# A graph-transformer layer on eight cores: packed bias columns, another order in the V stage, W1's first low parts behind the last pow, two sub-tiles turned by TensorE

## The chip, the cores and the metric

The kernel runs on the 8 cores of one Trainium2 chip. Each core does one eighth of the batch on its own; they exchange nothing. The time is the device time of the slowest core in microseconds (us). Five engines of a core matter: TensorE (PE in the profile), VectorE (DVE), ScalarE (ACT), GpSimd (POOL) and SyncE (SP), which issues most transfers.

## The reference

One pre-norm transformer layer over 128 graphs of 64 nodes and 512 features, in float32:

```python
nx = layernorm(x, ln1_g, ln1_b)
q, k, v = (nx @ W + b for W, b in ((Wq, bq), (Wk, bk), (Wv, bv)))      # 8 heads of 64
scores = where(adj, q @ k.T / sqrt(64), -1e9)                          # 64 x 64 per graph and head
x = x + softmax(scores) @ v @ Wo + bo
x = x + gelu(layernorm(x, ln2_g, ln2_b) @ W1 + b1) @ W2 + b2           # exact gelu, 512 -> 2048 -> 512
```

## The kernel before, in words

A core holds 16 graphs, 1024 rows. They are 8 sub-tiles of 128 rows (`SUBS`), in two tiles of 4 (`TILES`, `SL`). The layernorms are numbered through: 0 to 7 are the first of sub-tiles 0 to 7, 8 to 15 the second. So "sub-tile 12" is the second layernorm of sub-tile 4.

Every large product is made of three float32r products (`three`, L823 to L828): operands are cut into a high part (rounded, by ScalarE's `cut_hi` or `out_zT`) and a low part (the rest, by `cut_lo` on GpSimd or VectorE, and `lo_zT` on VectorE), and hi x lo, hi x hi and lo x hi are added up in PSUM. A weight comes in chunks of 128 rows; a chunk can be used when both parts are there. V, Q and K have 4 chunks each.

A layernorm goes through the engines: VectorE `row_stats` and `mean_and_variance`, GpSimd `norm_power` (a pow of one column), VectorE `centre` and `normalise`, then the rows `z` (two buffers) are turned: by TensorE (`turn`, L892, four transposes into PSUM) or, from sub-tile 12 on, by VectorE (`turn`, L647, sixteen 32x128 transposes into SBUF). ScalarE and VectorE cut the turned rows into parts.

The program of each engine is an order written out by hand, with semaphores between the engines.

- *V stage.* TensorE warms up with products of the identity (`warm_up`, L992) around `spread_ln1` (L986, one-row products that lay ln1_g and ln1_b over the partitions in PSUM), turns sub-tile 0 and then makes V of sub-tiles 0 to 3 (`first_v`, L880, twelve products each), with the turn of the next sub-tile after the sixth product. Then come Q and K of tile 0.
- *Tile 1 and attention of tile 0.* V, Q and K units of tile 1 stand between the attention steps of tile 0. Each attention step ends in `project_out` (ps_x), `residual` and the second layernorm, whose rows TensorE turns.
- *MLP.* `hidden(q)` makes a 128-feature slice of the hidden layer (ps_unit), `cut_h` on VectorE splits it after the gelu into two buffers, `down(q)` adds it to the output sums. `cut_h(q)` waits for `down(q - 2)`. For tile 0, eight hidden slices are made ahead, between the attention steps of tile 1; the loop then does `down(q)` and `hidden(8 + q)` in turn, then the last downs without a hidden between them. VectorE splits and normalises the sub-tiles 12 to 15 beside it.

SyncE's queue brings x, weights and rows in the order of its issues; ScalarE's brings ln1_g, ln1_b and the three bias columns.

Of the kernel before, what the change touches and what calls it, by code (L numbers as in the profile page):

```python
# [26 lines left out]
P = 128  # L27
# [17 lines left out]
WARM_UP = (9, 8, 5)  # L45
# [9 lines left out]
def build_program():  # L55
# [10 lines left out]
    bq, bk = arg("bq", [P, KC]), arg("bk", [P, KC])  # L66
    b1 = arg("b1", [P, FC])
# [15 lines left out]
    with ctx:  # L83
# [8 lines left out]
        bq_col = keep("bq_col", [P, KC])  # L92
        bk_col = keep("bk_col", [P, KC])
        b1_col = keep("b1_col", [P, FC])
# [147 lines left out]
        DVE_CHUNKS = (V_CHUNK + 1, Q_CHUNK + KC - 1)  # L242
# [8 lines left out]
        def turned_by_vector(m):  # L251

            return m >= SUBS + SL
# [5 lines left out]
        def turned(m):  # L259

            if turned_by_vector(m):
                return zT_rows[:, m % SL, :, :]
            return ps_zT_other if m < SUBS and m % 2 else ps_zT[:, :, :]
# [12 lines left out]
        def _(sp):  # L276
# [16 lines left out]
            load_wv(0)  # L293
            load_wv(1)
            load_x(1)
            load_wv(2)
            load_wv(3)
# [4 lines left out]
            for c in range(KC):  # L302
                load_square(wk, Wk, wk_loaded, c)
            for n in range(SL, SUBS):
# [38 lines left out]
        def _(pool):  # L343
# [34 lines left out]
            norm_power(0)  # L378
            norm_power(1)
            cut_lo(V_CHUNK)  # L380
            cut_lo(V_CHUNK + 2)
            cut_lo(V_CHUNK + 3)
# [25 lines left out]
            norm_power(SUBS + 2)  # L408
            cut_lo(W1_CHUNK)
# [3 lines left out]
            norm_power(SUBS + 3)  # L413
# [18 lines left out]
        def _(act):  # L432
# [70 lines left out]
            for col, dst in ((bq, bq_col), (bk, bk_col), (b1, b1_col)):  # L503
                act.dma_start(dst[:, :], col).then_inc(cols_loaded, 16)
            act.wait_ge(consts_set, 2)
            act.activation(table_probe[:, :], neg_half[:, :], ACT.Copy)
            cut_hi(V_CHUNK)
            out_zT(0)
            for c in range(1, KC):
                cut_hi(V_CHUNK + c)  # L510
# [11 lines left out]
            act.wait_ge(cols_loaded, 16 * 3)  # L522
# [77 lines left out]
        def _(dve):  # L600
# [38 lines left out]
            def turn(m):  # L639

                dve.wait_ge(z_ready, m + 1)
                if m >= SUBS:
                    dve.wait_ge(zT_ready, m - SUBS + 1)
# [82 lines left out]
            mean_and_variance(0)  # L726
            centre(0)
            normalise(0)
            row_stats(1)
            mean_and_variance(1)  # L730
            lo_zT(0)
            centre(1)
            cut_lo(V_CHUNK + 1)
            normalise(1)
            row_stats(2)
            mean_and_variance(2)
            lo_zT(1)
            centre(2)
            normalise(2)
            row_stats(3)  # L740
            mean_and_variance(3)
            lo_zT(2)
            centre(3)
            normalise(3)
            dve.wait_ge(cols_loaded, 16 * 3)
# [18 lines left out]
            for n in range(SL):  # L764
# [6 lines left out]
                else:  # L771
                    lo_zT(SUBS + n - 1)
# [308 lines left out]
```

## Time and profile before

| | us |
|---|---|
| median of 3 runs (lowest, highest) | 313.94 (312.22, 314.09) |
| the profiled execution: time | 314.01 |
| its span, slowest core (all cores) | 312.5 (308.0 to 312.5) |
| TensorE busy | 301.3 |
| VectorE, GpSimd, ScalarE busy | 161.8, 107.0, 93.0 |

The span runs from the first to the last instruction of a core. A busy engine is one that executes; waits and issues of transfers are not counted. A timeline's number in brackets is the idle time before a group and what ended it.

### The profile page before, as it was taken

What the parts mean: (1) busy time and instruction counts of PE and PEld (TensorE: products, weight loads), DVE (VectorE), ACT (ScalarE), POOL (GpSimd) and SP (SyncE); (2) the same over time, 40 slices, a digit from 0 to 9 for tenths busy, and PEclk for the clock granted to TensorE, in tenths of its full rate; (3) what the DMA queues carried; (4) which work ended last, traced back from release to release, by engine and by line L of the source; (5) the groups of instructions that cost most, each with busy time, mean ns of one, the idle gap of its engine ahead of it and who ended that gap; (6) DMA issues with size and microseconds to landing.
All of it is one profiled execution on the core that took longest, in us unless ns stands there. A gap on an engine that the chain in (4) does not pass through costs nothing.

```text
span 312.5 us, 5147 instructions; the slowest of 8 cores (308.0 to 312.5 us)
## 1 busy us (share of the span) xinstructions
PE 301.3 (96%) x1792; PEld 245.4 (79%) x1792; DVE 161.8 (52%) x308; ACT 93.0 (30%) x163; POOL 107.0 (34%) x94
## 2 busy tenths in 40 slices
PE   7979999999999999999999999999999999999994
PEld 5857788887876778777888888878888888888883
DVE  1585761446687553665589998964431212112123
ACT  2226435332345235556752213300101010100100
POOL 1345875893013516669099322700000000000000
PEclk9999999999999999999999999999999999999999
DMA  6999500000220095013290000000020000000003
GB/s 142 313 261 215 99 0 3 0 2 2 83 54 0 4 272 164 3 23 114 73 259 6 0 3 0 1 0 2 24 111 3 0 0 0 2 0 0 2 0 135
DMA packets 10302, 18.57 MB, mean 59 GB/s; under 512 B 1314, under 2 KB 1442, under 8 KB 10276
## 3 DMA queue, kind: packets, MB, share of 16 engines
q1 hardware_dynamic: 9840, 18.22, 20.7%
q8 instruction: 15, 0.25, 0.4%
q14 instruction: 11, 0.09, 0.1%
q10 hardware_dynamic: 436, 0.02, 0.1%
HBM read 16.14 MB, written 2.10 MB: 58 GB/s over the span
## 4 chain that ended last, share of the span: by engine, by line
PE 87%; DVE 6%; issue 4%; POOL 1%; ACT 1%; DVEq 0%; ACTq 0%; POOLq 0%
PE ps_unit L826 15%; PE ps_unit L828 14%; PE ps_unit L827 14%; PE ps_o L828 4%; PE ps_o L827 4%; PE ps_o L826 4%; PE ps_x L826 3%; PE ps_s L906 3%; PE ps_unit L992 3%; PE ps_x L828 2%; PE ps_x L827 2%; PE ps_s L826 2%; PE ps_s L828 2%; PE ps_pT L828 2%; PE ps_s L827 2%
## 5 line engine op out<-in xcount | busy, mean ns | idle before, releaser
L360 POOL TENSOR_TENSOR w_lo<-w_raw,w_hi 128x512 fp32r<-128x512 f32 x32 | 43.2, 1371 | 28.5 <-ACT w_hi L437 28.5
L497 ACT ACTIVATE h<-ps_unit,b_col 128x512 f32<-128x512 f32 x24 | 16.5, 687 | 116.5 <-PE ps_unit L828 116.5
L826 PE MATMUL ps_unit<-yT_lo,w_hi 128*128 128x512 f32 x128 | 50.5, 394 | 0.1
L712 DVE CAST h_hi<-h 128x512 fp32r<-128x512 f32 x32 | 14.8, 461 | 68.0 <-PE ps_o L828 67.9
L827 PE MATMUL ps_unit<-yT_hi,w_hi 128*128 128x512 f32 x128 | 49.9, 390 | 0.0
L828 PE MATMUL ps_unit<-yT_hi,w_lo 128*128 128x512 f32 x128 | 49.9, 390 | 0.0
L354 POOL TENSOR_TENSOR rstd<-var_eps,neg_half 128x1 f32<-128x1 f32 x16 | 11.4, 714 | 51.2 <-DVE var_eps L614 51.0
L826 PEld LDWEIGHTS ps_unit<-yT_lo,w_hi 128*128 128x128 f32 x128 | 24.0, 188 | 5.3 <-issue 0.2
L828 PEld LDWEIGHTS ps_unit<-yT_hi,w_lo 128*128 128x128 f32 x128 | 24.0, 188 | 5.1
L827 PEld LDWEIGHTS ps_unit<-yT_hi,w_hi 128*128 128x128 f32 x128 | 24.0, 188 | 4.8
L714 DVE TENSOR_TENSOR h_lo<-h,h_hi 128x512 fp32r<-128x512 f32 x32 | 24.9, 777 | 3.3
L826 PE MATMUL ps_o<-w_lo,h_hi 128*128 128x512 f32 x64 | 24.9, 389 | 0.0
L828 PE MATMUL ps_o<-w_hi,h_lo 128*128 128x512 f32 x64 | 24.9, 389 | 0.0
L827 PE MATMUL ps_o<-w_hi,h_hi 128*128 128x512 f32 x64 | 24.9, 389 | 0.0
L647 DVE STREAM_TRANSPOSE zT_rows<-z 32x128 f32<-32x128 f32 x64 | 19.4, 303 | 0.8
L437 ACT ACTIVATE w_hi<-w_raw 128x512 fp32r<-128x512 f32 x32 | 18.7, 622 | 0.0
L827 PEld LDWEIGHTS ps_o<-w_hi,h_hi 128*128 128x128 f32 x64 | 12.0, 188 | 2.5
L826 PEld LDWEIGHTS ps_o<-w_lo,h_hi 128*128 128x128 f32 x64 | 12.0, 188 | 2.5
L828 PEld LDWEIGHTS ps_o<-w_hi,h_lo 128*128 128x128 f32 x64 | 12.0, 188 | 2.5
L826 PE MATMUL ps_x<-wo_lo,oT_hi 128*128 128x512 f32 x32 | 13.1, 408 | 0.3 <-DVE oT_lo L690 0.3
L607 DVE BATCH_NORM_STATS2 stats<-rows 128x6 f32<-128x512 f32 x16 | 11.0, 690 | 4.5 <-DMA rows<-x 4.1
L826 PE MATMUL ps_unit<-zT_lo,wk_hi 128*128 128x512 f32 x32 | 13.2, 411 | 0.0
(119 smaller groups left out, 587.7 us busy)
## 6 DMA issues: line engine op xcount, KB each, us to landing
w_raw<-W SPq DMA_DIRECT2D x16, 256.0 KB, 6.3
w_raw<-W SPq DMA_DIRECT2D x4, 1024.0 KB, 6.7
rows<-x SPq DMA_DIRECT2D x8, 256.0 KB, 9.7
out<-rows SPq DMA_DIRECT2D x8, 256.0 KB, 2.2
wv_raw<-Wv SPq DMA_DIRECT2D x4, 256.0 KB, 8.0
wq_raw<-Wq SPq DMA_DIRECT2D x4, 256.0 KB, 8.6
wk_raw<-Wk SPq DMA_DIRECT2D x4, 256.0 KB, 9.3
wo_raw<-Wo SPq DMA_DIRECT2D x1, 1024.0 KB, 12.8
```

What stands on the lines that cost most here:

```text
L354: pool.tensor_tensor(rstd[:, m, :], var_eps[:, m, :], neg_half[:, :], ALU.pow).then_inc(rstd_ready, 1)
L360: pool.tensor_tensor(lo, raw, hi.bitcast(FP32), ALU.subtract).then_inc(w_ready_pool, 1)
L437: act.activation(hi, raw, ACT.Copy).then_inc(w_hi_ready, 1)
L497: act.activation(h[:, q % RING, :], ps_unit[q % 2][:, :], ACT.Gelu, bias=b1_col[:, q % FC:q % FC + 1])\
L607: dve.bn_stats(stats[:, m, :], rows[:, m % SUBS, :]).then_inc(stats_ready, 1)
L647: ins = dve.transpose(zT_rows[b:b + 32, m % SL, :, a:a + 32], source[a:a + 32, :, b:b + 32])
L712: dve.tensor_copy(h_hi[:, q % 2, :], h[:, q % RING, :]).then_inc(h_hi_ready, 1)
L714: dve.tensor_tensor(h_lo[:, q % 2, :], h[:, q % RING, :], h_hi[:, q % 2, :].bitcast(FP32), ALU.subtract)\
L826: pe.matmul(ps, lhs_hi, rhs_lo, start=start, stop=False)
L827: pe.matmul(ps, lhs_hi, rhs_hi, start=False, stop=False)
L828: return pe.matmul(ps, lhs_lo, rhs_hi, start=False, stop=stop)
L906: ins = pe.matmul(ps_s[part, hp, g, :], qT[i][part, hp, tokens], kT[i][part, hp, tokens], start=True, stop=True)
```

## The change

It has five parts. The three bias columns become one input of 24 columns, loaded by SyncE behind Wk's chunks. In the V stage, x's second sub-tile is loaded ahead of Wv; VectorE takes the statistics of sub-tile 1 before it centres sub-tile 0, normalises 1 before it takes the low part of 0, and takes over V's fourth chunk instead of its second; ScalarE cuts three V chunks ahead of the first turned rows; GpSimd does the second pow behind the first low part; TensorE's warm-up is 4, 3 and 2 products instead of 9, 8 and 5. In tile 0's second layernorm, GpSimd's pow of sub-tile 11 comes before the first four W1 low parts, TensorE projects out ahead of the turn of sub-tile 10, and VectorE takes that one's low part later. Sub-tiles 12 and 13 are turned by TensorE, behind `hidden(9)` and `hidden(11)`.

```diff
-WARM_UP = (9, 8, 5)
+WARM_UP = (4, 3, 2)
...
-        DVE_CHUNKS = (V_CHUNK + 1, Q_CHUNK + KC - 1)
+        DVE_CHUNKS = (V_CHUNK + KC - 1, Q_CHUNK + KC - 1)
...
-            return m >= SUBS + SL
+            return m >= SUBS + SL + 2
...
-            return ps_zT_other if m < SUBS and m % 2 else ps_zT[:, :, :]
+            return ps_zT_other if m % 2 and not SUBS <= m < SUBS + SL else ps_zT[:, :, :]
...
             load_x(0)
-            load_wv(0)
-            load_wv(1)
             load_x(1)
-            load_wv(2)
-            load_wv(3)
+            for c in range(KC):
+                load_wv(c)
...
+            sp.dma_start(cols_sb[:, :], cols).then_inc(cols_loaded, 16)
             for n in range(SL, SUBS):
                 load_x(n)
...
             norm_power(0)
+            cut_lo(V_CHUNK)
             norm_power(1)
-            cut_lo(V_CHUNK)
+            cut_lo(V_CHUNK + 1)
             cut_lo(V_CHUNK + 2)
-            cut_lo(V_CHUNK + 3)
...
             norm_power(SUBS + 2)
+            norm_power(SUBS + 3)
             cut_lo(W1_CHUNK)
...
-            norm_power(SUBS + 3)
             add_bv(SUBS - 1)
...
-            for col, dst in ((bq, bq_col), (bk, bk_col), (b1, b1_col)):
-                act.dma_start(dst[:, :], col).then_inc(cols_loaded, 16)
...
-            cut_hi(V_CHUNK)
+            for c in range(KC - 1):
+                cut_hi(V_CHUNK + c)
             out_zT(0)
-            for c in range(1, KC):
-                cut_hi(V_CHUNK + c)
+            cut_hi(V_CHUNK + KC - 1)
             out_zT(1)
...
                 dve.wait_ge(z_ready, m + 1)
-                if m >= SUBS:
-                    dve.wait_ge(zT_ready, m - SUBS + 1)
+                dve.wait_ge(zT_done, m)
...
             row_stats(0)
             mean_and_variance(0)
+            row_stats(1)
             centre(0)
             normalise(0)
-            row_stats(1)
             mean_and_variance(1)
+            centre(1)
+            normalise(1)
             lo_zT(0)
-            centre(1)
-            cut_lo(V_CHUNK + 1)
-            normalise(1)
+            cut_lo(V_CHUNK + KC - 1)
             row_stats(2)
             mean_and_variance(2)
+            centre(2)
             lo_zT(1)
-            centre(2)
             normalise(2)
             row_stats(3)
             mean_and_variance(3)
+            centre(3)
             lo_zT(2)
-            centre(3)
             normalise(3)
...
-                else:
-                    lo_zT(SUBS + n - 1)
...
-                if 0 < n < SL - 1:
+                if n:
                     lo_zT(SUBS + n - 1)
...
-                turn(SUBS + SL + t)
+                if turned_by_vector(SUBS + SL + t):
+                    turn(SUBS + SL + t)
...
                 if m >= SUBS:
-                    pe.wait_ge(zT_ready, m)
+                    pe.wait_ge(zT_ready, min(m, SUBS + SL))
...
+                if m == SUBS + SL + 1:
+                    pe.wait_ge(x1_ready, SUBS)
...
+            project_out(SL - 1)
             turn(SUBS + SL - 2)
-            project_out(SL - 1)
             unit(1, UNITS - 2)
...
                 hidden(STASH + q)
+                if q in (1, 3):
+                    turn(SUBS + SL + q // 2)
```

The order of instructions shows three places. The first is ScalarE at the start of its program, where `wv` are V's chunks and `ps_zT`, `ps_x` the turned rows of sub-tiles 0 and 1. Before:

```order
L504 DMA bq_col<-bq 128x4
L504 DMA bk_col<-bk 128x4
L504 DMA b_col<-b 128x16
L506 ACTIVATE table_probe<-neg_half 128x1
L437 ACTIVATE wv_hi<-wv_raw 128x512
L447 ACTIVATE zT_hi<-ps_zT 128x4x128
L437 ACTIVATE wv_hi<-wv_raw 128x512 x3
L447 ACTIVATE zT_hi<-ps_x 128x4x128
```

And after the change:

```order
L498 DMA ln_rows<-ln_g 1x512
L499 DMA ln_rows<-ln_b 1x512
L501 ACTIVATE table_probe<-neg_half 128x1
L434 ACTIVATE wv_hi<-wv_raw 128x512 x3
L444 ACTIVATE zT_hi<-ps_zT 128x4x128
L434 ACTIVATE wv_hi<-wv_raw 128x512
L444 ACTIVATE zT_hi<-ps_x 128x4x128
```

The three bias loads are gone from this queue, and two more chunks are cut ahead of the first turned rows.

The second place is GpSimd between tile 0's second layernorms and the MLP: `rstd` is a pow, `w_0_lo` to `w_3_lo` are W1's low parts. Before:

```order
L371 TENSOR_TENSOR rows<-rows,bo_row 128x512 x8
L366 TENSOR_TENSOR v_64<-v_64,bv_row 128x512 x3
L354 TENSOR_TENSOR rstd<-var_eps,neg_half 128x1 x3
L360 TENSOR_TENSOR w_0_lo<-w_0_raw,w_0_hi 128x512 x4
L354 TENSOR_TENSOR rstd<-var_eps,neg_half 128x1
L366 TENSOR_TENSOR v_64<-v_64,bv_row 128x512
```

After:

```order
L368 TENSOR_TENSOR rows<-rows,bo_row 128x512 x8
L363 TENSOR_TENSOR v_64<-v_64,bv_row 128x512 x3
L351 TENSOR_TENSOR rstd<-var_eps,neg_half 128x1 x4
L357 TENSOR_TENSOR w_0_lo<-w_0_raw,w_0_hi 128x512 x4
L363 TENSOR_TENSOR v_64<-v_64,bv_row 128x512
```

The last of four pows, which waits for sub-tile 11's statistics, now stands ahead of the four low parts.

The third place is TensorE in the MLP of tile 0, after the change, between the end of `hidden(9)` and the start of `down(2)`:

```order
L819 MATMUL ps_unit<-yT_lo,w_2_hi 128x512
L820 MATMUL ps_unit<-yT_hi,w_2_hi 128x512
L821 MATMUL ps_unit<-yT_hi,w_2_lo 128x512
L887 MATMUL ps_zT<-ident,z 128x128 x4
L819 MATMUL ps_s<-w_2_lo,h_hi 128x512
L820 MATMUL ps_s<-w_2_hi,h_hi 128x512
```

The four transposes are new; before, the down-projection followed the hidden slice directly.

## Rows read from the trace of the kernel before

**Rows 1.** Page of the profile: span, busy time by engine, chain by engine, ScalarE's queue.

```profile
span 312.5 us, 5147 instructions; the slowest of 8 cores (308.0 to 312.5 us)
...
PE 301.3 (96%) x1792; PEld 245.4 (79%) x1792; DVE 161.8 (52%) x308; ACT 93.0 (30%) x163; POOL 107.0 (34%) x94
...
q10 hardware_dynamic: 436, 0.02, 0.1%
...
PE 87%; DVE 6%; issue 4%; POOL 1%; ACT 1%; DVEq 0%; ACTq 0%; POOLq 0%
```

**Rows 2.** Windows: stretch, its length, busy us (instructions) by engine, clock, DMA share, GB/s.

```profile
0.00:31.50 31.50, 27.00 (x118) 21.49 (x118) 15.93 (x31) 11.13 (x20) 11.52 (x18) 1.00 0.88 232
21.31:25.26 3.95, 3.40 (x16) 2.57 (x17) 2.86 (x7) 1.20 (x2) 0.55 (x1) 1.00 0.91 245
154.00:192.00 38.00, 38.00 (x170) 31.46 (x169) 34.39 (x80) 12.81 (x23) 21.00 (x17) 1.00 0.21 56
```

**Rows 3.** Timeline of TensorE, start: start, length, instruction, count, idle before.

```profile
2.09 4.18 PE L992 MATMUL ps_unit<-ident 128*128 128x128 f32 x18 [2.09 <-POOL ident L348]
6.20 2.08 PE L986 MATMUL ps_o<-ln_rows,ones 1*128 1x512 f32 x4
...
11.78 1.06 PE L892 MATMUL ps_zT<-ident,z 128*128 128x128 f32 x4
12.63 1.96 PE L992 MATMUL ps_unit<-ident 128*128 128x128 f32 x10
14.35 1.36 PE L880 MATMUL ps_unit<-wv_hi,zT_hi 128*128 128x512 f32 x4
...
25.26 0.63 PE L892 MATMUL ps_x<-ident,z 128*128 128x128 f32 x4 [0.55 <-DVE z L636]
```

**Rows 4.** Timeline of all engines, first high part of z, and the end of V.

```profile
12.94 0.60 ACT L447 ACTIVATE zT_hi<-ps_zT 128x512 fp32r<-128x512 f32 x1 [7.62 <-PE ps_zT L892]
...
27.25 4.25 POOL L360 TENSOR_TENSOR wq_lo<-wq_raw,wq_hi 128x512 fp32r<-128x512 f32 x3 [4.35 <-ACT wq_hi L437]
...
31.64 0.47 PE L826 MATMUL ps_unit<-zT_lo,wq_hi 128*128 128x512 f32 x1 [0.26 <-POOL wq_lo L360]
```

**Rows 5.** Transfer issues at 2.9 us: SyncE's fifth, with its time to landing.

```profile
wv_raw<-Wv SPq DMA_DIRECT2D x1, 256.0 KB, 9.3
```

**Rows 6.** Timeline of TensorE in core 6: warm-up, V's first wait, turn 3.

```profile
2.08 3.67 PE L992 MATMUL ps_unit<-ident 128*128 128x128 f32 x18 [2.08 <-POOL ident L348]
...
6.73 2.05 PE L992 MATMUL ps_unit<-ident 128*128 128x128 f32 x16
...
12.41 0.47 PE L880 MATMUL ps_unit<-wv_hi,zT_hi 128*128 128x512 f32 x1 [1.21 <-ACT wv_hi L437]
...
21.93 0.63 PE L892 MATMUL ps_x<-ident,z 128*128 128x128 f32 x4 [0.56 <-DVE z L636]
```

**Rows 7.** Timelines of GpSimd, VectorE and TensorE around sub-tiles 10 and 11.

```profile
99.70 5.48 POOL L360 TENSOR_TENSOR w_lo<-w_raw,w_hi 128x512 fp32r<-128x512 f32 x4
107.82 1.03 POOL L354 TENSOR_TENSOR rstd<-var_eps,neg_half 128x1 f32<-128x1 f32 x1 [2.64 <-DVE var_eps L614]
...
99.84 1.70 DVE L636 SCALAR_TENSOR_TENSOR z<-z,rstd,b_row 128x512 f32<-128x512 f32 x1
101.46 0.74 DVE L690 TENSOR_TENSOR oT_lo<-ps_o,oT_hi 128x256 fp32r<-128x256 f32 x2
...
108.95 0.75 DVE L636 SCALAR_TENSOR_TENSOR z<-z,rstd,b_row 128x512 f32<-128x512 f32 x1 [0.51 <-POOL rstd L354]
...
101.80 0.63 PE L892 MATMUL ps_zT<-ident,z 128*128 128x128 f32 x4 [0.99 <-DVE z L636]
```

**Rows 8.** Timelines of VectorE and TensorE at VectorE's last turn.

```profile
197.72 5.05 DVE L647 STREAM_TRANSPOSE zT_rows<-z 32x128 f32<-32x128 f32 x16
...
204.29 0.47 PE L826 MATMUL ps_s<-w_lo,h_hi 128*128 128x512 f32 x1 [0.60 <-DVE h_lo L714]
```

**Rows 9.** Chain of waits: a turn inside TensorE's stream (start, us).

```profile
44.14 0.44 PE ps_zT L892 x4
```

More of the change, by code:

```diff
@@ L65, in build_program @@
     W1, W2 = arg("W1", [DIM, FF]), arg("W2", [FF, DIM])
-    bq, bk = arg("bq", [P, KC]), arg("bk", [P, KC])
-    b1 = arg("b1", [P, FC])
+    cols = arg("cols", [P, 2 * KC + FC])
     bv, bo, b2 = (arg(n, [DIM]) for n in ("bv", "bo", "b2"))
@@ L91, in build_program @@
         ident = keep("ident", [P, P])
-        bq_col = keep("bq_col", [P, KC])
-        bk_col = keep("bk_col", [P, KC])
-        b1_col = keep("b1_col", [P, FC])
+        cols_sb = keep("cols_sb", [P, 2 * KC + FC])
+        bq_col, bk_col, b1_col = cols_sb[:, 0:KC], cols_sb[:, KC:2 * KC], cols_sb[:, 2 * KC:]
         neg_half = keep("neg_half", [P, 1])
@@ L521, in _ @@
             out_unit(0, 3)
-            act.wait_ge(cols_loaded, 16 * 3)
+            act.wait_ge(cols_loaded, 16)
             act.wait_ge(bq_scaled, 1)
@@ L741, in _ @@
             mean_and_variance(3)
+            centre(3)
             lo_zT(2)
-            centre(3)
             normalise(3)
-            dve.wait_ge(cols_loaded, 16 * 3)
+            dve.wait_ge(cols_loaded, 16)
             dve.tensor_scalar(bq_col[:, :], bq_col[:, :], QSCALE, None, ALU.mult).then_inc(bq_scaled, 1)
@@ L1068 @@
                                                             "W1", "W2", "bv", "bo", "b2")}
-    for n in ("bq", "bk", "b1"):
-        repeated[n] = np.ascontiguousarray(given[n].reshape(-1, P).T)
+    repeated["cols"] = np.ascontiguousarray(np.concatenate([given[n].reshape(-1, P) for n in ("bq", "bk", "b1")]).T)
     in_maps = []
```

## The prediction

> **What bounds the kernel now.** I read the page first, then windows by stage, and last the timelines of the few stretches where TensorE is not full. The page says that TensorE is the bound: it is busy 96% of the span, and 87% of the chain that ended last lies on it [rows 1]. So a change pays only where TensorE idles, and whatever it adds to TensorE's queue is paid in full. The cores end between 308.0 and 312.5 us [rows 1], and the slowest, core 3, is the one read here. The windows show where the slack is: 4.5 us of the first 31.5, none in 154 to 192 [rows 2]. Time is the profiled execution's own: 314.0 us, of which 312.5 us are span, and 1.5 us lie around it; the median of the runs, 313.94, is the same, so I add changes of the span to 314.0. One per cent, 3.1 us, is about what a measurement of this kernel can tell from no change.
>
> **The V stage, before.** In core 3 TensorE warms up with identity products until 6.2, spreads ln1 over the partitions (6.2 to 8.2), warms up again until 11.78, and only then turns sub-tile 0 [rows 3]. ScalarE has its high part at 13.54 [rows 4]. The V products start at 14.35 [rows 3], wait in their middle for sub-tile 1, and from then on a sub-tile takes 3.95 us, of which TensorE is busy 3.4 [rows 2]. The turn of sub-tile 3 starts at 25.26 [rows 3]; GpSimd's three Wq low parts follow it (27.25 to 31.50), and TensorE waits for the last until 31.64 [rows 4]. From there it is full up to 101, so the time of turn 3 sets the end: what it gains, the kernel gains.
>
> **Part 1, the V stage after, at TensorE's full rate.** VectorE now takes both first sub-tiles before it waits. ScalarE must however cut three V chunks before the high part of sub-tile 0, and GpSimd's second pow stands behind the first low part.
> - The loads decide the start. The third V chunk is the fifth load of its queue before and after. It landed 9.3 us after its issue at 2.9, thus at 12.2 [rows 5]. Cutting it (0.62) and sub-tile 0's high part (0.60) with gaps of 0.2 give 13.6 for the first V product, against 14.35. The three bias loads leave the start of the queue. All 436 packets of ScalarE's queue took 0.1% of the span's DMA time [rows 1], which bounds their worth from below at nearly nothing; from above a landing one place earlier is about 1 us. I take 0.
> - Turn 1 no longer waits (its rows are ready at about 12). VectorE goes on from 14.2 with the low part of V chunk 3 (1.1), statistics and centring of sub-tile 2 (2.5 with gaps), low part 1 (0.7) and the normalisation (0.8), giving turn 2 at 19.0 to 19.3. TensorE's 3.4 us a sub-tile then bind, and turn 3 is at 22.4 to 22.7. That is 2.6 to 2.9 us earlier, if TensorE runs at its full rate; I use 2.9, as VectorE's gaps are the first to shrink.
>
> **Part 2, the shorter warm-up.** In core 3 an identity pass took 0.21 us to start after the one before (18 in 4.18 us, at turn 0 four in 1.06), and at turn 3 0.11 (four in 0.63); the last ten of the warm-up, 1.96 us instead of 2.34, hold the change, at about 13.9 [rows 3]. The windows call the granted clock 1.00 all along [rows 2], but by this spacing the engine ran at the lower of its two levels, 1.2 GHz, until then. In core 6 the rise came within the first 18 passes (3.67 us instead of 4.18), at about 5, and its next 16 took 2.05 us [rows 6]. So before the rise the engine had done 3.0 us of full products in core 6, and in core 3 5.7 us since the one-row products ended at 8.2. After the change there are 4, 3 and 2 warm-up products instead of 9, 8 and 5, and between about 10 and 13.6 TensorE has nothing. The V products then begin at the lower level. With a rise 3.0 to 5.7 us after the start, half of that stretch is lost: 1.5 to 2.9 us, of which the wait for sub-tile 2 (0.5) hides a part. Turn 3 then comes at 23.4 to 24.8, a gain of 0.5 to 1.9. The slowest of eight cores counts, so I take 1.2.
> The Trainium skill (TensorE: Matmul & The Clock Gate, Part 1, "What's actually happening") says that "the default state is throttled, and activity releases the throttle", which speaks against cutting warm-up work. The trace agrees, with 0.213 and 0.111 us a pass. By that rule the gain is the 1.2, without it 2.9.
>
> **Part 3, the last two sub-tiles of tile 0.** TensorE waited 0.99 us for the rows of sub-tile 10 and turned them at 101.80. The normalisation took 1.70 us, as the first W1 low part ran on GpSimd beside it from 99.70 [rows 7]. Now GpSimd waits there, the normalisation should take 0.75 as that of sub-tile 11 does at 108.95 [rows 7], and the output projection goes first. It needs the attention's low parts, which follow the normalisation on VectorE: with 0.95 saved, 101.46 becomes 100.5, they end at 101.25, and the projection starts at about 101.5 instead of the turn at 101.80. With the turn now dense (0.44 instead of 0.63) that is 0.5 us. But the four W1 low parts (5.48 us) now start with the end of the last pow (107.82 + 1.03 = 108.85 before, about 107.75 after), and meet the normalisation of sub-tile 11. If it takes 1.70 again, its rows come at 109.6, and TensorE, at the same place at 109.55, waits 0.3. Both ends: 0 to 0.5; I take 0.3, since the same pair of instructions collided at 99.84. The low parts end at 113.2, and the first hidden unit needs the fourth at about 114.2: covered, with 1 us. GpSimd has nothing but one bias addition there until 119.
> The Trainium skill (SBUF — State Buffer, "SBUF: two separate sides") calls the port that VectorE and GpSimd share an exclusive lock, held for the whole instruction. The 1.70 us agree. By it part 3 is worth 0.2 to 0.3; without it 0.5.
>
> **Part 4, sub-tiles 12 and 13 turned by TensorE.** Two turns come into a stretch where TensorE is busy 38.00 of 38.00 us [rows 2]. Four passes cost 0.44 us in such a stream, as at 44.14 [rows 9], so 0.88; with a start-up gap each (0.06) 1.0 is the upper end. They are paid in full: 0.9. Their rows are ready 1 us before and need no wait. VectorE loses two blocks of 5.05 us, which were hidden. The one stall, TensorE's 0.60 (0.76 with the drain) before 204.29, comes after VectorE's last turn, 197.72 to 202.77, behind which the next split of h stands [rows 8]. That turn (sub-tile 15) stays on VectorE, and it stands behind a split that waits for a down-projection of TensorE. So the earlier relief cannot reach it, and the stall stays.
>
> The packed bias load lands with the Wk chunks before it, at about 21.5; VectorE wants it behind turn 3's rows, at 23 or later: no cost. Later order is unchanged.
>
> **Sum.** -1.2 - 0.3 + 0.9 = -0.6: 313.4 us. Its own range, from the ends above: 314.0 - 1.9 - 0.5 + 0.9 = 312.5 to 314.0 - 0.5 + 1.0 = 314.5.
>
> **Rivals.**
> 1. *TensorE is at its full rate when V starts, or rises at once.* For it: core 6 had risen before its V products, and an idle gap of 1.21 us at 12.41 left its passes fast; its turn 3, at 21.93, came 3.3 us before core 3's [rows 6]. Against: it needed more warm-up than the new kernel has. 314.0 - 2.9 - 0.3 + 0.9 = 311.7. Loads one place earlier (1 us) would make it 310.7. Chance 0.2.
> 2. *Slower: the lower level lasts.* For it: in core 3 the rise came 11.8 us after the first product [rows 3]. Each us of the lower level from 13.6 on costs half a us. A rise after more than 4.3 us gives less than my forecast, after more than 5.5 the parts 1 and 3 no longer pay part 4, and the kernel is slower than 314.0. If it lasted up to turn 3, the V stage would take 6.0 + 6.0 + 2.6 us (twelve products at twice 0.23 with a turn of 0.85, twice, and six), turn 3 comes at 28.2, and the time is 314.0 + 2.9 - 0.3 + 0.9 = 317.5; with a rise after 8.5 us it is 315.5. Against: the V products are dense, and no core needed over 5.7 us behind the one-row products. Chance 0.16.
> 3. *The stall at 204 goes too*, if the last split is not behind turn 15. The order speaks against it. 313.4 - 0.8 = 312.6. Chance 0.07.
> 4. *Nothing moves in V*, as the loads come later in the new order: 314.0 - 0.3 + 0.9 = 314.6. Chance 0.07. The forecast has the other 0.5.
>
> **Numbers.** Forecast 313.4. The range is 311.0 to 315.8: it takes in rival 1 without its earliest loads and rival 2 up to a rise after 9 us. Faster by over 1% (under 310.8) needs rival 1 with early loads: 0.07. Slower by over 1% (over 317.1) is the far end of rival 2: 0.04. Within 1%: 0.89.
>
> **What would show it.** The spacing of the first V passes: 0.23 us or 0.43, and where it changes. The start of turn 3 in the slowest core: 23.4 to 24.8 (forecast), 22.5 (rival 1), over 25.3 (rival 2). The third V chunk's cut at 12.2 as the last thing before the high part. The normalisations of sub-tiles 10 and 11 at 0.75 and 1.70. Two rows of 0.44 us between 165 and 180 with no wait before them. A wait of 0.6 before the down-projection that follows VectorE's last turn. I am wrong if V starts well before 13 in the slowest core, if the turns cost more than 0.5 us each, or if GpSimd's W1 parts make the hidden units wait.

## The result, and the profile after

The changed kernel takes 311.54 us (median of 20 runs, 310.77 to 312.95), the kernel before 312.99 in as many runs beside it (310.44 to 314.09). The ratio is 0.9956, 95% interval 0.9941 to 0.9972: 1.4 us or 0.44% less. By the bound of 1% that is no change; the interval says that it is a small gain. The forecast was 313.4 within 311.0 to 315.8, and 0.89 for "within 1%". In some executions the cores of a die were granted a lower clock and the time was longer: ratios, intervals and counts of core spans leave those out, medians do not. The profiled execution took 312.66 us; its slowest core is core 4, with a span of 311.1, and the other seven end between 308.4 and 309.0.

The page of the changed kernel (compare [rows 1]):

```profile
span 311.1 us, 5078 instructions; the slowest of 8 cores (308.4 to 311.1 us)
...
PE 299.8 (96%) x1774; PEld 243.0 (78%) x1774; DVE 155.1 (50%) x276; ACT 93.0 (30%) x163; POOL 106.6 (34%) x94
...
q10 hardware_dynamic: 4, 0.00, 0.0%
...
PE 88%; DVE 4%; issue 3%; DMA 2%; ACT 1%; POOL 1%; SPq 0%; DVEq 0%; ACTq 0%; POOLq 0%
```

TensorE is the bound as before. ScalarE's queue has lost 432 packets. The transfers, which had no share of the chain, now have 2%: TensorE's start hangs on a load.

**The start.** The timeline of TensorE in core 4 (start, length, instruction, count, idle before it and what ended that), to be read beside [rows 3]:

```profile
2.08 2.04 PE L987 MATMUL ps_unit<-ident 128*128 128x128 f32 x8 [2.08 <-POOL ident L345]
4.05 2.08 PE L981 MATMUL ps_o<-ln_rows,ones 1*128 1x512 f32 x4
6.06 1.65 PE L987 MATMUL ps_unit<-ident 128*128 128x128 f32 x6
8.07 1.09 PE L887 MATMUL ps_zT<-ident,z 128*128 128x128 f32 x4 [0.36 <-DVE z L631]
8.95 1.06 PE L987 MATMUL ps_unit<-ident 128*128 128x128 f32 x4
12.14 2.04 PE L873 MATMUL ps_unit<-wv_hi,zT_hi 128*128 128x512 f32 x4 [2.13 <-ACT zT_hi L444]
...
16.54 1.77 PE L873 MATMUL ps_unit<-wv_lo,zT_hi 128*128 128x512 f32 x4
18.15 1.08 PE L873 MATMUL ps_unit<-wv_hi,zT_hi 128*128 128x512 f32 x4
...
22.95 0.63 PE L887 MATMUL ps_x<-ident,z 128*128 128x128 f32 x4
```

Sub-tile 0 is turned at 8.07 in place of 11.78. Four V passes of 512 columns take 2.04 us at 12.14, still 1.77 at 16.54, and 1.08 at 18.15. In the single records they start 0.43 us apart up to 17.82 and 0.23 from 18.15 on, the first 6.0 us behind the first V product. So this core made all of sub-tile 0's V at the lower clock level; in the seven others the first product at the higher rate comes 0.3 to 4.3 us behind. Turn 3 is 2.3 us earlier than in [rows 3] all the same, with no wait before it. In core 3 the first V product is at 10.27 and turn 3 at 19.59; over the eight cores the mean of turn 3 goes from 24.6 to 20.3. Core 4 is the exception, for its loads. What SyncE's fifth load, the third V chunk issued at 2.9, took to its landing, in core 4 and then in core 3 (before: 9.3, [rows 5]):

```profile
wv_raw<-Wv SPq DMA_DIRECT2D x1, 256.0 KB, 7.8
```
```profile
wv_raw<-Wv SPq DMA_DIRECT2D x1, 256.0 KB, 5.6
```

That load landed at 11.0 in the mean of the cores before (9.8 to 12.2) and at 9.1 after (8.5 to 10.7).

**Sub-tiles 10 and 11.** Timelines of VectorE, GpSimd and TensorE in core 4, beside [rows 7]:

```profile
97.71 0.74 DVE L631 SCALAR_TENSOR_TENSOR z<-z,rstd,b_row 128x512 f32<-128x512 f32 x1
...
105.89 1.70 DVE L631 SCALAR_TENSOR_TENSOR z<-z,rstd,b_row 128x512 f32<-128x512 f32 x1
...
105.75 5.46 POOL L357 TENSOR_TENSOR w_lo<-w_raw,w_hi 128x512 fp32r<-128x512 f32 x4
...
99.38 0.47 PE L819 MATMUL ps_x<-wo_lo,oT_hi 128*128 128x512 f32 x1 [0.70 <-DVE oT_lo L684]
...
102.22 0.60 PE L887 MATMUL ps_zT<-ident,z 128*128 128x128 f32 x4
...
107.84 0.63 PE L887 MATMUL ps_zT<-ident,z 128*128 128x128 f32 x4 [0.21 <-DVE z L631]
```

The collision with GpSimd's W1 low parts (1.70 in place of 0.74) has moved from sub-tile 10 to 11, as forecast. From turn 9 to the first product of the hidden units it is 16.27 us, before 16.34.

**The down projection.** The two new turns, and then VectorE, GpSimd and TensorE around VectorE's last turn, beside [rows 8]:

```profile
163.23 0.60 PE L887 MATMUL ps_zT<-ident,z 128*128 128x128 f32 x4
...
174.60 0.60 PE L887 MATMUL ps_x<-ident,z 128*128 128x128 f32 x4
...
194.41 1.50 DVE L706 CAST h_hi<-h 128x512 fp32r<-128x512 f32 x1 [1.50 <-PE ps_o L821]
196.01 1.59 DVE L708 TENSOR_TENSOR h_lo<-h,h_hi 128x512 fp32r<-128x512 f32 x1
197.52 5.04 DVE L641 STREAM_TRANSPOSE zT_rows<-z 32x128 f32<-32x128 f32 x16
...
193.09 1.29 POOL L357 TENSOR_TENSOR w_lo<-w_raw,w_hi 128x512 fp32r<-128x512 f32 x1 [4.15 <-ACT w_hi L434]
194.33 5.67 POOL L373 TENSOR_TENSOR rows<-rows,b_row 128x512 f32<-128x512 f32 x4
...
204.08 0.47 PE L819 MATMUL ps_s<-w_lo,h_hi 128*128 128x512 f32 x1 [1.62 <-DVE h_lo L708]
```

The turns have no wait before them. But TensorE's one wait here is 1.62 us, in all eight cores (1.61 or 1.62), where it was 0.60. Below, the "stretch" is the time from the first product of the down projection (that is at 152.35 here) to its last, which each core's records give: 152.97 us before (152.93 to 152.98 over the cores), 154.97 after (154.94 to 154.99). It is so steady that 0.1 us can be read from it, while the start differs by 1 us and more from core to core.

**The last microseconds.** What follows the last product, up to the end of the span, takes 3.7 to 4.9 us before and 3.8 to 5.1 after, different from core to core, with means of 4.4 and 4.5. It is 4.93 in core 3 before and 3.79 in core 4 after. So the 1.4 us between the spans of the two slowest cores are 2.2 from the start of the stretch (154.57 and 152.35), 2.0 lost in it, and 1.1 that belong to no part of the change.

### The profile page after: what moved, and what is told of

It reads as the page before. It is cut to its first block, busy times and chain, and to the rows that moved or that the text cites. A ratio compares the mean times of both kernels' runs of the same rounds, so it can differ in the third digit from the quotient of the medians.

```text
span 311.1 us, 5078 instructions; the slowest of 8 cores (308.4 to 311.1 us)
## 1 busy us (share of the span) xinstructions
PE 299.8 (96%) x1774; PEld 243.0 (78%) x1774; DVE 155.1 (50%) x276; ACT 93.0 (30%) x163; POOL 106.6 (34%) x94
## 4 chain that ended last, share of the span: by engine, by line
PE 88%; DVE 4%; issue 3%; DMA 2%; ACT 1%; POOL 1%; SPq 0%; DVEq 0%; ACTq 0%; POOLq 0%
PE ps_unit L819 15%; PE ps_unit L821 14%; PE ps_unit L820 14%; PE ps_o L819 4%; PE ps_o L821 4%; PE ps_o L820 4%; PE ps_unit L873 3%; PE ps_x L819 3%; PE ps_s L901 3%; DMA wv_raw<-Wv 2%; PE ps_x L821 2%; PE ps_x L820 2%; PE ps_s L819 2%; PE ps_pT L819 2%; PE ps_s L821 2%
## 5 line engine op out<-in xcount | busy, mean ns | idle before, releaser
L706 DVE CAST h_hi<-h 128x512 fp32r<-128x512 f32 x32 | 16.4, 513 | 76.4 <-PE ps_o L821 76.4
L494 ACT ACTIVATE h<-ps_unit,cols_sb 128x512 f32<-128x512 f32 x24 | 16.5, 687 | 117.5 <-PE ps_unit L821 112.8
L708 DVE TENSOR_TENSOR h_lo<-h,h_hi 128x512 fp32r<-128x512 f32 x32 | 24.8, 776 | 3.7 <-DVE h_hi L706 0.5
L819 PE MATMUL ps_s<-w_lo,h_hi 128*128 128x512 f32 x32 | 12.7, 397 | 1.6 <-DVE h_lo L708 1.6
L819 PE MATMUL ps_x<-wo_lo,oT_hi 128*128 128x512 f32 x32 | 13.1, 409 | 1.1 <-DVE oT_lo L684 1.1
```

Of the source, the lines that this page charges most:

```text
L494: act.activation(h[:, q % RING, :], ps_unit[q % 2][:, :], ACT.Gelu, bias=b1_col[:, q % FC:q % FC + 1])\
L706: dve.tensor_copy(h_hi[:, q % 2, :], h[:, q % RING, :]).then_inc(h_hi_ready, 1)
L708: dve.tensor_tensor(h_lo[:, q % 2, :], h[:, q % RING, :], h_hi[:, q % 2, :].bitcast(FP32), ALU.subtract)\
L819: pe.matmul(ps, lhs_hi, rhs_lo, start=start, stop=False)
```

## The experiments

**Theory.** (1) The start gained from three things together: the loads, the short warm-up and the new orders. (2) The two turns cost what was forecast, but the relief of VectorE lets GpSimd run ahead, and its four b2 additions then take the port that VectorE needs for the split of h(9). **Rivals:** one of the three at the start did all of it; the longer wait has nothing to do with GpSimd. "Q start" below is the start of the Q stage's second group of products (third part), mean over the cores of the profiled execution: 31.73 before, 27.40 after, and 27.2 to 27.8 in the six other runs with the same start.

**1. The bias loads back at the start.**

```diff
-            sp.dma_start(cols_sb[:, :], cols).then_inc(cols_loaded, 16)
+            for col, dst in ((bq, bq_col), (bk, bk_col), (b1, b1_col)):
+                act.dma_start(dst[:, :], col).then_inc(cols_loaded, 16)
```

> The changed kernel with the three bias loads back at the start on ScalarE's queue. Theory A (the small loads held up the large ones): the third V chunk lands about 1.9 us later than in the changed kernel (mean over cores 9.1, before 11.0), the first V product starts at 11.5 to 13 in place of 10.1 to 10.7, the Q stage about 1.5 to 2 us later, and the time is 1 to 2 us over the changed kernel's 311.5. Rival B (the start moved by the new order and the shorter warm-up alone, the prediction's own price of 0 for the loads): landing within 0.4 us of 9.1, first V product at 10.1 to 10.7, time within 0.5 of 311.5.

Measured: ratio to before 1.004 (1.0025 to 1.0054), 314.09 us. The third V chunk lands at 10.9 in the mean (9.7 to 12.4), the first V product starts at 12.4 (changed kernel 10.6), and Q at 29.37. Core 6, transfer and TensorE:

```profile
wv_raw<-Wv SPq DMA_DIRECT2D x1, 256.0 KB, 8.9
```
```profile
13.29 2.04 PE L875 MATMUL ps_unit<-wv_hi,zT_hi 128*128 128x512 f32 x4 [3.27 <-ACT zT_hi L444]
```

Theory A holds for the landing and the stages, and the time rises more than it said (2.5 us over the changed kernel's, with 1 to 2 expected). Three loads in 432 small packets cost the large load behind them 1.9 us against the changed kernel's profile, and 1.7 against the mean of 9.2 over the seven profiles with the packed start. Without moving them the whole change would have been a loss.

**2. The long warm-up back.**

```diff
-WARM_UP = (4, 3, 2)
+WARM_UP = (9, 8, 5)
```

> The changed kernel with the long warm-up (22 matrix products of 512 columns in place of 9). Theory A (in the changed kernel the loads, not the warm-up, are late, and the V stage costs what its products cost at the clock it has): the warm-up now ends its turns about 12.5 to 14, as before, so that the first V product starts at 13 to 14 in place of 10.1 to 10.7, but at the full clock level from its first product; the Q stage starts 0.5 to 1.5 us later than in the changed kernel and the time is 0.5 to 1.5 over its 311.5. Rival B (the short warm-up costs as much as it gives, since 2.2 to 3.3 us of V products run at the lower level): Q stage and time within 0.4 of the changed kernel's. Rival C (the early low level is a loss): Q stage earlier, time 0.5 to 1.5 under it.

Measured: ratio 0.9977 (0.996 to 0.9994), 312.11 us; Q start 28.02, 0.5 later than the seven others' mean. The time is in theory A's range, but the interval overlaps the changed kernel's (0.9941 to 0.9972), so it alone doesn't tell the two apart; and theory A's picture is not what came (nor have the warm-up's products 512 columns: the rows show 128). Seven cores had the higher clock level at 5.6 to 7.8, during the warm-up, and one at 13.9. Core 4, then core 0:

```profile
7.48 2.05 PE L987 MATMUL ps_unit<-ident 128*128 128x128 f32 x16
...
11.07 1.17 PE L873 MATMUL ps_unit<-wv_hi,zT_hi 128*128 128x512 f32 x4
...
16.12 0.70 PE L873 MATMUL ps_unit<-wv_hi,zT_lo 128*128 128x512 f32 x2 [0.58 <-DVE zT_lo L647]
```
```profile
11.77 1.06 PE L887 MATMUL ps_zT<-ident,z 128*128 128x128 f32 x4
12.62 1.89 PE L987 MATMUL ps_unit<-ident 128*128 128x128 f32 x10
14.27 1.18 PE L873 MATMUL ps_unit<-wv_hi,zT_hi 128*128 128x512 f32 x4
```

Where the clock is up early, V starts at 11.1 at full rate and then waits 0.58 for VectorE's low part: the speed has little to buy. (Core 5, up at 7.8 too, starts V at 13.14 because its chunk lands at 11.68.) Where it isn't, the warm-up runs at the lower level and itself holds the V products until 14.27. That is what core 3 showed before [rows 3].

**3. The packing alone on the kernel before**, its three bias loads replaced by the one behind Wk.

```diff
-            for col, dst in ((bq, bq_col), (bk, bk_col), (b1, b1_col)):
-                act.dma_start(dst[:, :], col).then_inc(cols_loaded, 16)
+            sp.dma_start(cols_sb[:, :], cols).then_inc(cols_loaded, 16)
```

> The kernel before with the bias columns packed behind the weights, and nothing else changed. Theory A (two things hold the first V product: the fifth load, 1.4 us behind its landing, and the long warm-up, which ends at 14.3 where the clock level is still low): the third V chunk lands about 1.9 us earlier (mean 9.1 in place of 11.0), but the first V product still starts at 14.2 to 14.4 in cores at the low level and moves to 11 only in cores whose clock has risen; the Q stage moves by 0 to 0.7 us in most cores, the time by 0 to -0.8. Rival B (the load alone holds it, as forecast): V starts at landing plus 1.4 in all cores, 10.3 to 11, and the time falls by 1.5 to 2. Rival C (nothing): landing unchanged within 0.4.

Measured: ratio 1.0007 (0.9988 to 1.0025). The third chunk lands at 9.5 in the mean. Five cores start V at 13.1 to 14.5, the three whose clock rose at 7.2 to 7.8 at 10.6 to 11.2. Theory A, with a landing 0.4 later than it said: without the shorter warm-up the earlier loads buy nothing where the clock is late.

**4. The short warm-up alone on the kernel before.**

```diff
-WARM_UP = (9, 8, 5)
+WARM_UP = (4, 3, 2)
```

> The kernel before with the warm-up of 9 in place of 22 products, and nothing else changed. Theory A: the third V chunk lands as before (mean 11.0, 9.8 to 12.2 over the cores), the first V product starts 1.4 to 1.6 us behind it (mean 12.4 in place of 13.4), the clock rises 2 to 3.3 us behind the first V product, the Q stage starts 0 to 0.8 us earlier, and the time moves by 0 to -0.8. Rival B (the shorter warm-up alone is what gained in the changed kernel): Q stage 2 us or more earlier, time -2. Rival C (it costs, because V products run at the low level for longer): Q stage and time 0.3 to 1.5 later.

Measured: ratio 0.9997 (0.9979 to 1.0016), Q start 30.45. The time is theory A's, the start of V isn't (10.2 in place of 12.4). In the old order two V chunks are there early, V begins with them and stops for the third. Core 4:

```profile
10.11 1.19 PE L880 MATMUL ps_unit<-wv_hi,zT_hi 128*128 128x512 f32 x2
12.44 1.57 PE L880 MATMUL ps_unit<-wv_hi,zT_hi 128*128 128x512 f32 x2 [1.13 <-ACT wv_hi L437]
```

In seven cores the first product at the higher rate comes only 5.8 to 8.9 us behind the first V product (16.2 to 19.0). The eighth, core 1, had the level at 12.20 and lost it behind a wait for sub-tile 1:

```profile
12.20 0.63 PE L880 MATMUL ps_unit<-wv_hi,zT_lo 128*128 128x512 f32 x2
14.41 0.65 PE L892 MATMUL ps_x<-ident,z 128*128 128x128 f32 x4 [1.58 <-DVE z L636]
...
15.71 1.91 PE L880 MATMUL ps_unit<-wv_lo,zT_hi 128*128 128x512 f32 x4
```

Its products start 0.23 us apart at 12.20, 0.43 from 15.29 on, and 0.23 again from 18.52. So early V products with stops among them buy little: the work moves ahead, and the higher level comes later than theory A had it (2 to 3.3 us behind).

**5. The edits of experiments 3 and 4 together on the kernel before: all of the start but the new orders.**

> The kernel before with both the packed bias columns and the short warm-up, so that of the changes at the start only the new orders of the V stage (x ahead of the V chunks, the low parts, the second pow) are missing. Read by the second product group of the Q stage's third part, whose mean over the cores was 31.73 in the kernel before, 30.84 with the packing alone, 30.45 with the short warm-up alone and 27.40 in the changed kernel. Theory A (each of the three carries a share and the orders the largest): 29.2 to 29.9, so that the orders are worth 1.8 to 2.5 us. Rival B (packing and warm-up only gain together, and the orders are worth nothing): 27.2 to 28.0. Rival C (packing and warm-up are worth nothing without the new orders): 30.8 to 31.7.

Measured: ratio 0.9936 (0.9905 to 0.9967); Q start 28.80, between the theory's band and rival B's. Packing and warm-up, within 0.1% of the kernel before when alone, are together worth 0.64%, 2.0 us, and the orders a further 1.3 us of Q start (28.80 less 27.5). The times don't show the orders' share: experiment 7's kernel, which has them and the same stretch of 152.97, has a ratio of 0.9927 against 0.9936, each known to 0.2 to 0.3%. The mean core spans do: 0.8 us under those of the kernel before on the same chip here, with four runs, and 1.9 in experiment 7. What the orders take away is seen in core 5, where sub-tiles 2 and 3 are still waited for:

```profile
17.71 0.63 PE L889 MATMUL ps_zT<-ident,z 128*128 128x128 f32 x4 [0.58 <-DVE z L633]
...
21.66 0.63 PE L889 MATMUL ps_x<-ident,z 128*128 128x128 f32 x4 [0.55 <-DVE z L633]
```

**6. Part 3 undone.** W1's first low parts ahead of the last pow, turn 10 ahead of the projection, and VectorE's low part of sub-tile 10 in its old place (not in the lines shown).

```diff
             norm_power(SUBS + 2)
-            norm_power(SUBS + 3)
...
             cut_lo(W1_CHUNK + 3)
+            norm_power(SUBS + 3)
...
-            project_out(SL - 1)
             turn(SUBS + SL - 2)
+            project_out(SL - 1)
```

> The changed kernel with W1's first low parts ahead of the last pow and turn 10 ahead of the output projection again. Theory A (what normalisation 10 gains, 1.70 to 0.74, is lost again by normalisation 11, and the rest is 0.07): normalisation 10 takes 1.70 and 11 takes 0.75 again, and the stretch from turn 9 to the first hidden unit is 16.3 to 16.4 us against 16.27 in the changed kernel; time within 0.3 of it. Rival B (the price of the forecast, 0.3, or more): 16.55 to 16.8. Rival C (the part is a loss): under 16.2.

Measured: ratio 0.9974 (0.995 to 0.9999), not to be told from the changed kernel's. Turn 9 to the first hidden unit takes 16.29 to 16.34 us in every core, against 16.22 to 16.27 in the changed kernel, so part 3 is worth 0.05 to 0.07. Normalisation 10 takes 1.70 again and 11 takes 0.75.

**7. VectorE turns sub-tiles 12 and 13 again.**

```diff
-            return m >= SUBS + SL + 2
+            return m >= SUBS + SL
-                if q in (1, 3):
-                    turn(SUBS + SL + q // 2)
```

> The changed kernel with sub-tiles 12 and 13 turned by VectorE again. Theory A (the relief of VectorE is what let GpSimd's b2 additions run into the last split of h): the two TensorE turns (0.44 to 0.47 each) go, the normalisations and the last W2 low part are late again, the split of h(9) takes 0.5 in place of 1.5, TensorE's wait at 204 falls from 1.62 to 0.60, and the stretch from the first to the last product of the down projection falls from 154.98 to 152.97; the time is 1.5 to 2.2 under the changed kernel's 311.5. Rival B (the longer wait comes from the last turn of the scores' products or from part 3, not from the relief): the wait stays at 1.6, the stretch falls by the two turns alone to 154.1, time 0.7 to 1.0 under.

Measured: ratio 0.9927 (0.991 to 0.9944), 310.45 us; stretch 152.97, TensorE's wait 0.60. Exactly the two numbers of before. GpSimd and VectorE, core 1:

```profile
189.99 1.51 POOL L357 TENSOR_TENSOR w_lo<-w_raw,w_hi 128x512 fp32r<-128x512 f32 x1 [4.15 <-ACT w_hi L434]
191.45 5.69 POOL L373 TENSOR_TENSOR rows<-rows,b_row 128x512 f32<-128x512 f32 x4
```
```profile
191.31 0.47 DVE L706 CAST h_hi<-h 128x512 fp32r<-128x512 f32 x1 [0.96 <-PE ps_o L821]
191.88 1.60 DVE L708 TENSOR_TENSOR h_lo<-h,h_hi 128x512 fp32r<-128x512 f32 x1
```

The order in which the two engines come decides: here the cast starts 0.14 ahead of the additions and takes 0.47; in the changed kernel the additions start 0.08 ahead (194.33, 194.41), and it takes 1.50. The kernel before, core 3, has the order of this run:

```profile
195.63 0.47 DVE L712 CAST h_hi<-h 128x512 fp32r<-128x512 f32 x1 [0.96 <-PE ps_o L828]
...
195.78 5.67 POOL L376 TENSOR_TENSOR rows<-rows,b_row 128x512 f32<-128x512 f32 x4
```

The time is 1.1 us under the changed kernel's, less than theory A's 1.5 to 2.2; it is the stretch that decides against rival B (154.1).

**8. The b2 additions held back in the changed kernel** until the low part of h(9) is cut.

```diff
+            pool.wait_ge(h_parts_ready, 2 * SL + 2)
             for n in range(SL, SUBS):
                 add_b2(n)
```

> The changed kernel, with GpSimd's four b2 additions of the other half (5.67 each) held until the low part of h(9) is cut. Theory A (those additions hold the port that VectorE's split of h(9) and h_lo want): the cast of that split falls from 1.50 to about 0.5 and the h_lo from 1.59 to about 0.9, TensorE's wait at 204 falls from 1.62 to 0 to 0.3, the stretch of the down projection from 154.98 to 153.3 to 153.6, the time is 1.3 to 1.7 under the changed kernel's 311.5. Rival B (VectorE is late there because of the order of its own work, not because of GpSimd): the wait stays over 1.2, time within 0.4 of 311.5. Rival C (the additions moved back land on the split of h(10) or the first halves of the output): a wait as long appears behind 206 or at the end, time within 0.4 or above.

Measured: ratio 0.9932 (0.9912 to 0.9953), 310.84 us; stretch 153.1, and TensorE, which waited 1.62 us, waits nowhere in 192 to 212. Core 3, windows (length, busy us and instructions by engine) and VectorE:

```profile
192.00:212.00 20.00, 20.00 (x90) 16.48 (x89) 14.32 (x33) 2.81 (x5) 5.62 (x5) 1.00 0.00 0
```
```profile
192.61 0.43 DVE L707 CAST h_hi<-h 128x512 fp32r<-128x512 f32 x1 [1.50 <-PE ps_o L822]
193.14 0.69 DVE L709 TENSOR_TENSOR h_lo<-h,h_hi 128x512 fp32r<-128x512 f32 x1
```

GpSimd's additions beside the split are the whole of the wait; the turn of sub-tile 15 keeps its place in VectorE's order. The time falls by 0.7 us, not by theory A's 1.3 to 1.7, although the stretch gives 1.87: in this profile the start is 0.3 us later, and what follows the last product takes 5.1 us in the mean of the cores instead of 4.5. Whether the held additions have to do with that wasn't tested.

**9. The same wait on the kernel before.**

> The kernel before, with GpSimd's b2 additions held until the low part of h(9) is cut and nothing else changed. Theory A: the wait at 204.29 falls from 0.60 to under 0.2, the stretch of the down projection from 152.97 to 152.2 to 152.5, the time by 0.4 to 0.8 against the kernel before, a ratio of 0.9975 to 0.9987. Rival B (the wait is the transposes'): wait 0.5 to 0.6, ratio 0.999 to 1.001.

Measured: no wait, as theory A has it, but a ratio of 0.995 (0.9931 to 0.997), twice the gain expected. These runs, and those of experiments 3 and 4, were on a chip that granted less. In the kernel of experiment 3, core 0, the windows of 6 us (the first number after the five engines is the granted clock)

```profile
162.00:168.00 6.00, 6.00 (x24) 5.03 (x23) 5.70 (x7) 1.21 (x2) 6.00 (x5) 0.81 0.40 149
168.00:174.00 6.00, 6.00 (x24) 4.99 (x23) 5.69 (x17) 0.91 (x2) 4.23 (x4) 0.81 0.00 0
```

hold 24 products each, where the kernel before had 28. Further on, the timelines of VectorE, GpSimd and TensorE in the same core

```profile
197.82 1.50 DVE L709 CAST h_hi<-h 128x512 fp32r<-128x512 f32 x1 [1.85 <-PE ps_o L825]
...
197.74 5.68 POOL L375 TENSOR_TENSOR rows<-rows,b_row 128x512 f32<-128x512 f32 x4
...
207.48 0.47 PE L823 MATMUL ps_s<-w_lo,h_hi 128*128 128x512 f32 x1 [1.61 <-DVE h_lo L711]
```

show the wait of 1.6 in an order of instructions that has 0.60 elsewhere. All 16 cores of experiments 3 and 4 have it, all 8 of experiment 5, on a chip without the dip, have 0.60. It seems that a TensorE that is 1 to 2 us late does to VectorE what the relief does: it has caught up when GpSimd's last W2 part comes, which takes 1.29 here, as in the changed kernel, and not 1.51. So the kernel before very likely waited 1.6 us on that chip too, which explains the gain of 1.5; it wasn't profiled there.

**10. The edits of experiments 7 and 8 together**: VectorE's turns, and the additions held.

> The changed kernel with sub-tiles 12 and 13 turned by VectorE again and with GpSimd's b2 additions held until the low part of h(9) is cut. Theory A (the lock is the whole of the stall, in the kernel before too): h_lo of the split before last falls from 1.60 to 0.69, VectorE's 16 transposes end 0.9 earlier, the wait of TensorE at 199 to 204 falls to under 0.2, and the stretch of the down projection is 152.2 to 152.5 (changed kernel 154.98, before 152.97); the time is 0.4 to 0.8 under that of the run with VectorE turns alone (310.45), so 309.7 to 310.1. Rival B (0.60 of the wait is VectorE's transposes themselves, 5.04 ahead of the split): the wait stays at 0.5 to 0.6, time within 0.3 of 310.45.

Measured on the chip with the dips: no wait, ratio 0.9876 (0.9858 to 0.9894), 311.95 us against 315.5; the stretch is 153.0 to 154.2, since the dip adds 1 to 2 us to it. So it was run again, beside the changed kernel.

**11. The changed kernel again.**

> The changed kernel once more, beside the next run on the same chip. Theory A: TensorE's wait in the down projection is 1.6 in every core; where a chip's clock dips in the stretch before (seen in three runs, 1.1 to 2.1 us), the kernel before has the wait of 1.6 as well, and the gain over it is 1 us more than on a chip without the dip. Without a dip: ratio 0.994 to 0.998, with one: 0.990 to 0.995. Rival B (the wait depends on nothing but the kernel's own order): ratio 0.994 to 0.998 in both cases.

Measured: ratio 0.9956 (0.994 to 0.9972), 311.85 us; stretch 154.96 and a wait of 1.6 in each core. No dip came, so this run doesn't part theory and rival; experiments 3 to 5 do.

**12. Experiment 10's kernel again, on the chip of experiment 11.**

> The version with VectorE's turns and the held b2 additions, beside the changed kernel on the same chip. Theory A: no wait at 204, a stretch of the down projection of 152.0 to 152.4 without a clock dip (153.0 to 154.3 with one), 2.5 to 2.9 us less than the changed kernel's on this chip; time 1.5 to 2.9 under the changed kernel's. Rival B (only the turns' 0.9 is saved beyond chance): 0.6 to 1.2 under.

Measured: ratio 0.9872 (0.984 to 0.9903), 309.27 us, the fastest of all and 2.6 under the changed kernel; stretch 152.17 in every core. Core 0, VectorE and GpSimd:

```profile
192.09 0.69 DVE L709 TENSOR_TENSOR h_lo<-h,h_hi 128x512 fp32r<-128x512 f32 x1
...
192.99 5.05 POOL L373 TENSOR_TENSOR rows<-rows,b_row 128x512 f32<-128x512 f32 x4 [1.28 <-DVE h_lo L709]
```

The stretches now give each price apart. Turns by TensorE: 153.10 - 152.17 = 0.93 for both. The port with VectorE's turns: 152.97 - 152.17 = 0.80. The port with TensorE's turns: 154.97 - 153.10 = 1.87.

## Why the prediction came out as it did

The time was inside the range and the class was right, but two terms were wrong, one at the start and one in the down projection, and they had opposite signs. That they nearly cancelled is luck. The prediction named a sign of being wrong that came: "if V starts well before 13 in the slowest core". It started at 12.14.

- **"The loads decide the start": right for the changed kernel, wrong for the one before.** After: landing 10.7 and first V product 12.14 in core 4, 1.44 behind it, forecast 1.4. Before: cores 0 to 2 had the chunk at 9.8 to 10.9 and still started V at 14.3 to 14.4. The warm-up at the lower clock level held them [rows 3], and experiment 3 shows that earlier loads don't move them.
- **"I take 0" for the bias loads: the step that failed at the start.** They cost the fifth load 1.9 us (experiment 1). I priced them by the DMA time of their queue, 0.1% [rows 1]; what counts is what they do to the loads queued at the same time. My own upper bound, one place or 1 us, was too low as well.
- **The clock (part 2): the mechanism right, the rise a little later than its upper end.** The first product at the higher rate came 6.0 us behind the first V product in the slowest core, forecast 3.0 to 5.7, in the others 0.3 to 4.3 behind. The price was as forecast: turn 3 stands 10.8 us behind the first V product there, and the forecast's 23.4 to 24.8 less 13.6 is 9.8 to 11.2. That it came at 22.95 is due to the loads. V began at the lower level, as forecast, and the cut paid all the same: the work done at that level is now work that has to be done anyway. The Trainium skill (TensorE: Matmul & The Clock Gate, Part 1, "What's actually happening") has activity release the throttle; the trace agrees (2.04 us for four passes at 12.14, 1.08 at 18.15). So does core 1 of experiment 4, where the higher rate was gone after an idle stretch.
- **Part 3 (0.3): the mechanism was right, a term was mis-sized.** Normalisations at 0.74 and 1.70. The projection starts 5.33 behind turn 9, where turn 10 stood at 5.62: 0.29, as forecast. Behind projection and turn 10, at the second product of the next unit, the gain is 0.50 (8.84 in place of 9.35), the forecast's 0.5. The mis-sized term is the wait for turn 11, forecast 0.3. The row says 0.21, but turn 11 starts 0.59 behind the last product where 0.23 is usual, and with the slower first steps of a restart 0.43 of the 0.50 are lost again. The part is worth 0.05 to 0.07.
- **Part 4 (0.9 for the turns): right, 0.93. "The stall stays": the step that failed.** The wait went from 0.60 to 1.62, with the restart 0.80 to 1.87. I asked whether the relief makes VectorE's last turn earlier, found that a down-projection holds it, and stopped. I did not ask who else had been waiting for VectorE: GpSimd, whose last W2 low part was slowed to 1.51 by normalisation 15 (193.92 before) and is now 1.29. Experiment 8 keeps the two engines apart, and the wait goes. The Trainium skill (SBUF — State Buffer, "SBUF: two separate sides") calls their port an exclusive lock, and these rows agree (1.50 in place of 0.43). I applied that in part 3 alone; it belonged to each pair of VectorE and GpSimd behind a step that was moved.
- **The rivals.** None gave the time by its own mechanism. Rival 2's condition came in core 4: a rise after more than 5.5 us should have made the kernel slower than 314.0; it didn't, as V began 1.46 us before the 13.6 from which the rival counts. Rival 1 had the right size (311.7) by the wrong reason: the clock was late in seven cores of eight, and the loads early. Rival 3 expected the stall to go; it grew.
- **The profile before flattered the start.** In its execution seven of eight cores had a late clock; where it was profiled again in variants with the long warm-up, 3 of 8 (experiment 3), 4 of 8 (9) and 7 of 8 (2) cores had it up before 8 us. Over 25 runs on one chip the mean core of the kernel before spans 309.5 us and the slowest core of a run 311.4; the changed kernel's 20 runs give 308.9 and 310.0. So the start gained 4.3 us in the two profiles but about 2.6 in the mean of the runs (0.6 + 2.0, the stretch's growth); with both kernels on one chip (experiment 11: 309.5 and 309.1) it is 2.4. The slowest core gained more, as the spread shrank: 41 of 200 core spans were 311 us or more before, 2 of 160 after. That isn't shown to be the short warm-up's work: experiment 2's kernel, with the long one, has 2 of 80.

## What to carry to other kernels

When a change relieves an engine that isn't the bound, list what now comes earlier on its neighbour: a lock-step of two engines at one port can be worth more than the work that was moved, and a wait that orders them (here one line, 0.8 to 1.9 us) is cheaper than leaving it to chance. A small load at the start is priced by what it delays, not by its bytes. And of eight cores' start, read all cores and more than one execution, before a term is built on the slowest.

## What the runs showed of the hardware

- VectorE and GpSimd at their shared port: it seems that the one that comes second waits out the other's instruction. A cast of 128x512 0.43 alone, 1.50 when it came 0.08 us behind an addition of GpSimd; the subtraction 0.69 and 1.60, the normalisation 0.75 and 1.70; GpSimd's four additions 5.04 and 5.67. A shift of 0.2 us between the engines thus moved TensorE by 1.1.
- The same warm-up of 22 products had the clock up at 5.1 us in one core and at 11.3 to 14.3 in the others, in one execution of one kernel. In the changed kernel's V stage, whose first products run without a stop, the first product at the higher rate came 0.3 to 6.0 us behind the first of them; with a stop among them (experiment 4, 1.13 in core 4) 5.8 to 8.9 us behind in seven cores. In the eighth the level rose, was gone after an idle stretch of 1.58 us, and rose again at 18.5.
- One of the three chips of the experiments granted as little as 0.81 in windows of 6 us between 150 and 180, in each of its four profiled runs. That cost the stretch 2.0 us on one die and 1.0 on the other (154.2 and 153.2 with no wait, experiment 9, against 152.17).
